# First attention: state product read ahead of the masks, folds moved into the tail, routing rows and scaled transposes written by ScalarE

## The chip, the cores and the metric

One Trainium2 chip, and one of its cores: the program runs on core 0 alone. The metric is the device time of one execution in microseconds. A profile of one execution stands beside the timed runs; its times are counted from the start of its span. The engines are named as in the profile: PE (TensorE matmul), PEld (TensorE's weight loads), DVE (VectorE), ACT (ScalarE), POOL (GpSimd), SP (SyncE). "DVEq" or "SPq" is that engine's sequencer. "L697" is line 697 of the kernel.

## The reference

The input x has four sequences of 1024 tokens with 128 features, in float32. Four residual blocks follow each other: a first attention, an expert block, a second attention, and the same expert block again.

```
x = x + attention_a(layernorm(x))          # 16 heads of 8, linear attention
x = x + ffn(layernorm(x))                  # 8 experts, the top 2 of each token
x = x + attention_b(layernorm(x))          # 16 heads, softmax with a distance bias
x = x + ffn(layernorm(x))

# attention_a, for each sequence, chunk by chunk of 128 tokens; q, k, v = silu(x @ W)
scores = (qi @ ki.T) * mask                # mask[i, j] = exp(-s * (i - j)) for i >= j, else 0
o      = scores @ vi + lam_q * (qi @ kv)   # kv is the running state, one 8 x 8 block per head
kv     = lam_c * kv + (ki * lam_k).T @ vi
# then a layer norm of o with gamma and beta, times a sigmoid gate, times Wo

# ffn: xn = layernorm(x) * g + b
abel   = gelu(xn @ abel_w + abel_b)
wdense = softmax of the two largest logits of xn @ gate_w
moe    = sum over experts of wdense * (gelu(xn @ w1 + b1) @ w2 + b2)
rot    = expm(gens[0]) @ expm(gens[1]) @ expm(gens[2])      # three 128 x 128 matrices
out    = x + abel * (1 - g) + (moe @ rot) * g               # g = sigmoid of a mix of both
```

## The kernel before, in words

The change touches the first attention alone, which runs from 28 us to some 310 us, and its hand-over to the first expert stage.

**Steps.** The 4 x 1024 tokens make 32 chunks of 128 tokens, eight to a sequence, and 8 parts of four chunks. The work is laid out in steps T from -4 to 31. In step T the core computes the scores of chunk T + 1, masks them, computes the values of chunk T, and updates the state by chunk T. Beside this, a list of small jobs for TensorE is spread over the steps (a_jobs). Each of the engines walks through the same steps in its own program, in an order written out by hand; they meet only at semaphores.

TensorE's order in step T (attn_a_tensor): the scores of chunk T + 1 (a_scores, L772), which need the masks of chunk T done; the state product "kv" (L811), in all steps but 7, 15, 23 and 31; the values of chunk T (a_values, L786 and L791); then the other jobs of the step. By T modulo 4 these are:

- 0: "cen" (centres the output of the part before) and "xt" (transposes the normalised input of the next part)
- 1: "k", "q", "v0" (projections of the next part)
- 2: "v1", "b", "var" (another projection; the output's bias part; its variance)
- 3: "a" (output projection) and "g" (gate)

Up to step 24 one or two jobs "ex" stand before them: products of the matrix exponential, whose results M and MT VectorE copies out (L243, L250). Later come "rot" and "b2", and "fold", eight products of four blocks each that multiply the experts' second weights by the rotation; ScalarE copies them (L596), SyncE stores them to the DRAM tensor w2f (L464), and the first expert stage loads them back as w2r (L1127). Last in a step come the routing jobs.

**Banks.** A job writes one of three PSUM banks, in turn. So a job can start only when the job three places before it in the list has been read by ScalarE or VectorE (a_read in a_tensor_job). L697 is the semaphore increment by which VectorE reports that it has read the state product.

**VectorE's order in step T** (attn_a_vector): the masks of chunk T + 1 (a_masks, L688, four products of 128 x 512 that read the scores from PSUM), the state (a_state: the product times a block mask, L696; the new state, L704), the normalisation of the next part's input (L676), the reads of M and MT and of "b", "var" and "a", and then the routing.

**Routing of the first expert stage.** Tokens are routed in units g = 0 to 5, of 8 tiles of 128 tokens (0 and 1) or of 4 tiles (2 to 5). A table (A_ROUTE) names the step of each piece: units 0 and 1 have their statistics in steps 12 and 20, and in steps 13 and 21 the roots (GpSimd, L925), the rows and the transposes. Unit 2 has its rows in step 25, unit 3 in step 28; 4 and 5 follow behind step 31. The pieces are: statistics and variances (VectorE), roots (GpSimd), normalised rows (route_normalise, L969: one VectorE operation for a tile of 128 x 128), "fx" (TensorE transposes the rows, L983, and VectorE writes them out scaled by the layer norm's gain and bias, L998, four tiles at once), "fa" (products with the abel and gate weights, L986; read by L1003 and L1004), the choice of two experts (route_choose, up to the gap of the two logits, L1033), a tanh of that gap (ScalarE, L1062), "fc" (counts, L990 and L991), ranks and weights (VectorE, L1048 to L1072), and the scatter of the rows to DRAM by indirect DMAs of GpSimd (L936), two for each tile. "fx" and "fc" take part in the order of the three banks as the other jobs do.

**ScalarE's order in step T** (attn_a_scalar): the copy of a part's output (L550) where one ends, a tanh of the routing, and the reads of those jobs that belong to it, in the order of the list: "xt" (L559), "k" (L563), "q" (four scaled copies, L569, and one more, L570), "v0" and "v1" (L576, L578), "g", "cen", "rot", "fold", "b2".

**The tail.** Behind step 31 stands a list DRAIN: cen, var, b, fx(4), a, fa(4), fc(4). GpSimd's order there mixes the scatters of unit 3 with the roots and the products of the output's gate (L516) and variance (L522). Then ScalarE loads another activation table (L1201), works through GELU and the residual (L1203) of units 0 to 4, takes the tanh of unit 5, and stores padding rows. VectorE finishes unit 5 and computes the table of tiles. SyncE loads the first tile (L1139) when the scatters, the padding rows, the weights and that table are complete.

Of the kernel before, what the change touches and what calls it, by code (L numbers as in the profile page):

```python
# [15 lines left out]
P = 128  # L16
# [102 lines left out]
def build(nc, I, out):  # L119
    SL = [float(x) for x in alibi_slopes()]  # L120
    ctx = ExitStack()
    with ctx:
# [48 lines left out]
        MR = sb("MR", [P, NT])  # L171
        MEAN = sb("MEAN", [P, NT])
# [38 lines left out]
        norm_row = sem("norm_row")  # L211
        norm_turned = sem("norm_rows_turned")
# [175 lines left out]
        FOLDS = {28: (0, 1, 2), 29: (3, 4), 30: (5, 6, 7)}  # L388
# [39 lines left out]
        DRAIN = [("cen", LAST), ("var", LAST), ("b", LAST), ("fx", 4, 0), ("a", LAST), ("fa", 4, 0), ("fa", 4, 1), ("fc", 4, 0)]  # L428
        A_ORDER = [j for T in range(FIRST_STEP, LAST_STEP) for j in a_jobs(T)] + DRAIN
        A_JOB = {j: at for at, j in enumerate(A_ORDER)}  # L430
        BY_SCALAR = ("xt", "k", "q", "v0", "v1", "g", "cen", "rot", "fold", "b2")
# [34 lines left out]
        def attn_a_gpsimd(e):  # L466
# [9 lines left out]
            for T in range(FIRST_STEP, LAST_STEP):  # L476
                n, k = divmod(T, GROUP)
                for g in a_route(T, "roots"):
                    roots(e, g)
                if k == 1 and n >= 1:  # L480
                    a_gate_o(e, n - 1)
                if k == 2 and n + 1 < PARTS:
                    a_read(e, "q", n + 1)
                    ql = QL[:, a_cols(n + 1)].rearrange("p (c n) -> p c n", n=P)
                    e.tensor_tensor(ql, ql, lamq[:, None, :].to_broadcast([P, GROUP, P]), ALU.mult).then_inc(a_ql, 1)
                    a_read(e, "v1", n + 1)
                    kn = KN[:, GROUP * ((n + 1) % 2):GROUP * ((n + 1) % 2) + GROUP, :]
                    e.tensor_tensor(kn, kn, lamk[:, None, :].to_broadcast([P, GROUP, P]), ALU.mult).then_inc(a_kn, 1)
                if k == 3 and n >= 1:
                    a_o_rstd(e, n - 1)  # L490
                if k == 3 and n + 1 < PARTS:
                    a_read(e, "g", n + 1)
                    if n >= 1:
                        a_done(e, "b", n - 1)
                    g_steps.add(e.tensor_scalar(GG[:, (n + 1) % 2, :], GT[:, :], gamT[:, 0:1], gamT[:, 0:1], ALU.mult, ALU.add))
                    e.tensor_scalar(GB[:, (n + 1) % 2, :], GT[:, :], betT[:, 0:1], betT[:, 0:1], ALU.mult, ALU.add).then_inc(a_gate, 1)
                if k == 3 and n + 2 < PARTS:
                    a_gpsimd_rstd(e, n + 2)
                for part in range(3):
                    for g in a_route(T, f"scatter{part}"):  # L500
                        scatter(e, g, part, 3)
            scatter(e, 3, 0, GROUP)
            roots(e, 4)
            a_gate_o(e, LAST)
            scatter(e, 3, 1, GROUP)
            a_o_rstd(e, LAST)
            scatter(e, 3, 2, GROUP)
            roots(e, 5)
# [19 lines left out]
        def attn_a_scalar(e):  # L528
# [4 lines left out]
            for T in range(FIRST_STEP, LAST_STEP):  # L533
# [3 lines left out]
                for g in a_route(T - 1, "choose"):  # L537
                    route_tanh(e, g)
                for j in a_jobs(T):
                    if j in A_SREAD:  # L540
                        a_scalar_read(e, j)
            a_copy_o(e, LAST)
            a_scalar_read(e, ("cen", LAST))
            route_tanh(e, 4)

# [6 lines left out]
        def a_scalar_read(e, j):  # L552
            kind, n = j
            b = a_bank(j)
            a_done(e, *j)
            if kind == "xt":
# [45 lines left out]
        def attn_a_vector(e):  # L602
# [10 lines left out]
            for T in range(FIRST_STEP, LAST_STEP):  # L613
                n, k = divmod(T, GROUP)
                if 0 <= T + 1 < CHUNKS:
                    a_masks(e, T + 1)
                if ("kv", T) in A_JOB:
                    a_state(e, T)
# [12 lines left out]
                for g in a_route(T, "normalise"):  # L631
                    for half in range(size_of(g) // GROUP):
                        route_normalise(e, g, half)
# [13 lines left out]
            route_normalise(e, 4, 0)  # L647
            a_vector_read(e, ("fx", 4, 0))
# [9 lines left out]
            route_normalise(e, 5, 0)  # L658
# [284 lines left out]
        def route_variances(e, g):  # L943
# [11 lines left out]
            e.sem_inc(r_stats, 1)  # L955

# [1390 lines left out]
```

## Time and profile before

| | us |
|---|---|
| three runs | 1364.78, 1370.85, 1371.83 |
| median | 1370.85 |
| the profiled execution | 1368.49 |
| its span | 1366.6 |
| first scores to first tile load | 28.4 to 340.3 |

Busy over the whole span: PE 1102.0 us (81%), DVE 786.6 (58%), ACT 761.8 (56%), POOL 398.8 (29%). In a row of the timeline the first number is the start, the second the time until the end of the last of the instructions that are merged in it, then engine, line, operation, output and inputs with their shapes and the count; the brackets say how long the engine had been idle and what released it. In the waits, "A <- B: x, n, m" says that A waited for B, x us in total, n times, m at the longest. The granted clock is given as a share: 1.00 is 2.4 GHz, 0.50 is 1.2 GHz.

### The profile page before, as it was taken

What the parts mean: (1) busy time and instruction counts of PE and PEld (TensorE: products, weight loads), DVE (VectorE), ACT (ScalarE), POOL (GpSimd) and SP (SyncE); (2) the same over time, 40 slices, a digit from 0 to 9 for tenths busy, and PEclk for the clock granted to TensorE, in tenths of its full rate; (3) what the DMA queues carried; (4) which work ended last, traced back from release to release, by engine and by line L of the source; (5) the groups of instructions that cost most, each with busy time, mean ns of one, the idle gap of its engine ahead of it and who ended that gap; (6) DMA issues with size and microseconds to landing.
All of it is one profiled execution on the core that took longest, in us unless ns stands there. A gap on an engine that the chain in (4) does not pass through costs nothing. (4 is left out here: it accounts for less than half of the span.)

```text
span 1366.6 us, 26362 instructions
## 1 busy us (share of the span) xinstructions
PE 1102.0 (81%) x8218; PEld 640.3 (47%) x8219; DVE 786.6 (58%) x2391; ACT 761.8 (56%) x1155; POOL 398.8 (29%) x387
## 2 busy tenths in 40 slices
PE   4898887862888983689999999999999863889880
PEld 2566555551777872222333233323333322778770
DVE  3768778765466546764345545554444534556446
ACT  2232222115454540478999888988899882454540
POOL 3223362754244442011001104110400522344431
PEclk9999898875899996799999999999999985999995
DMA  7010000126333335433300321032100134333336
GB/s 237 2 50 1 10 27 4 63 68 224 113 126 129 112 130 152 65 48 109 108 1 1 114 105 36 1 113 104 36 1 1 36 124 136 118 123 122 118 101 196
DMA packets 79051, 114.99 MB, mean 84 GB/s; under 512 B 14672, under 2 KB 53872, under 8 KB 78000
## 3 DMA queue, kind: packets, MB, share of 16 engines
q1 hardware_dynamic: 65888, 89.26, 20.1%
q0 software_dynamic: 9088, 20.00, 4.3%
q10 hardware_dynamic: 3984, 4.55, 1.7%
q8 instruction: 53, 0.87, 0.3%
q14 instruction: 38, 0.31, 0.1%
HBM read 56.39 MB, written 39.08 MB: 70 GB/s over the span
## 5 line engine op out<-in xcount | busy, mean ns | idle before, releaser
L2061 PE MATMUL pairC<-EX,V9b 128*9 128x512 f32 x2048 | 273.7, 607 | 4.5 <-DVEq L1988 2.0
L1189 POOL DMA_INDIRECT placed<-YG,DTI x156 | 152.4, 977 | 229.4 <-DVE YG L1318 197.6
L1734 ACT ACTIVATE EX<-pairA 128x1024 f32<-128x1024 f32 x171 | 179.0, 1047 | 21.2 <-DVE pairA L1947 14.1
L1734 ACT ACTIVATE EX<-pairJ 128x1024 f32<-128x1024 f32 x171 | 178.9, 1046 | 20.9 <-DVE pairJ L1947 14.6
L1734 ACT ACTIVATE EX<-pairB 128x1024 f32<-128x1024 f32 x170 | 177.9, 1046 | 21.7 <-DVE pairB L1947 17.2
L936 POOL DMA_INDIRECT routed<-XNR,DI x128 | 125.8, 982 | 194.5 <-DVE XNR L1072 159.6
L1422 PE MATMUL pairC<-w2r,HT 128*128 x1248 | 154.7, 277 | 3.9 <-issue 3.1
L1422 PEld LDWEIGHTS pairC<-w2r,HT 128*128 128x128 f32 x1248 | 149.3, 192 | 12.8 <-issue 10.2
L1214 ACT ACTIVATE XGT<-pairJ,lnbT,lngT 128x256 f32<-128x256 f32 x78 | 44.0, 564 | 146.0 <-PE pairJ L1405 146.0
L1255 ACT ACTIVATE HT<-pairA,WT 128x256 f32<-128x256 f32 x208 | 85.3, 471 | 60.8 <-PE pairA L1412 60.5
L1412 PE MATMUL pairA<-XGT,WT 128*128 128x256 f32 x416 | 102.7, 391 | 0.0
L1405 PE MATMUL pairJ<-ident,XG 128*128 128x128 f32 x156 | 33.9, 301 | 67.6 <-DMA WT<-W 67.4
L1412 PEld LDWEIGHTS pairA<-XGT,WT 128*128 128x128 f32 x416 | 77.2, 196 | 9.1
L1301 DVE TENSOR_TENSOR DT<-XG,HOT 128x32 f32<-128x32 f32 x78 | 15.1, 193 | 104.8 <-issue 68.2
L1309 DVE TENSOR_TENSOR YT<-pairC,b2all 128x256 f32<-128x256 f32 x78 | 33.1, 425 | 66.2 <-PE pairC L1422 60.8
L2049 PE MATMUL pairJ<-QB,KAb 32*128 32x512 f32 (+3 forms) x256 | 52.7, 407 | 7.8 <-DVE KBb L1895 6.4
L2061 PEld LDWEIGHTS pairC<-EX,V9b 128*9 128x9 f32 x2048 | 30.6, 88 | 60.5 <-issue 38.6
L1405 PEld LDWEIGHTS pairJ<-ident,XG 128*128 128x128 f32 x156 | 17.8, 146 | 85.6 <-issue 49.2
L925 POOL TENSOR_TENSOR RR<-VAR,half 128x8 f32<-128x8 f32 (+1 forms) x11 | 24.6, 2234 | 113.2 <-DVEq L955 113.2
L688 DVE TENSOR_TENSOR PA<-pairJ,maskT 128x512 f32<-128x512 f32 x64 | 41.1, 684 | 25.2 <-PE pairA L772 24.0
L2049 PE MATMUL pairA<-QB,KAb 32*128 32x512 f32 (+3 forms) x258 | 52.7, 403 | 1.5 <-ACT EX L1734 1.4
L2049 PE MATMUL pairB<-QB,KAb 32*128 32x512 f32 (+3 forms) x254 | 51.7, 402 | 1.4 <-ACT EX L1734 1.4
(360 smaller groups left out, 2059.5 us busy)
## 6 DMA issues: line engine op xcount, KB each, us to landing
WT<-W SPq DMA_DIRECT2D x78, 258.0 KB, 2.4
XG<-routed SPq DMA_DIRECT2D x78, 144.0 KB, 2.3
O<-placed SPq DMA_DIRECT2D x6, 1056.0 KB, 10.0
QB<-spreadQ SPq DMA_DIRECT2D x12, 512.0 KB
KAb<-spreadK SPq DMA_DIRECT2D x12, 512.0 KB
spreadQ<-QS SPq DMA_DIRECT2D x9, 512.0 KB, 5.0
spreadK<-QS SPq DMA_DIRECT2D x9, 512.0 KB, 5.1
W<-in_w_dram SPq DMA_DIRECT2D x2, 2048.0 KB, 8.6
```

The source lines that it names most:

```text
L688: e.tensor_tensor(PA[:, T % 2, s, :], bank[s], maskT[:, R * s:R * s + R, :].rearrange("p h n -> p (h n)"), ALU.mult).then_inc(a_masked, 1)
L936: e.indirect_dma_start(out=routed, out_offset=bass.IndirectOffsetOnAxis(ap=places_of(g)[:, t, x:x + 1], axis=0), in_=rows_of(g)[:, t, :], ...
L1189: e.indirect_dma_start(out=placed, out_offset=bass.IndirectOffsetOnAxis(ap=DTI[:, k, a:a + 1], axis=0), in_=YG[:, k, a, :], in_offset=None ...
L1214: e.activation(XGT[:, k, :], bank[k % 2][:, 0:TILE], ACT.Identity, bias=lnbT[:, 0:1], scale=lngT[:, 0:1]).then_inc(self.xt.sem, 1)
L1255: e.activation(HT[:, k, c, :], pairs[k % 2][:, c * TILE:(c + 1) * TILE], ACT.Gelu, bias=WT1[:, k, DF + c:DF + c + 1]).then_inc(self.hevac. ...
L1309: e.tensor_tensor(YT[:, :, :], bank[6 + k % 2][:, 0:TILE].rearrange("p (a n) -> p a n", n=P), b2all[:, bass.ds(x, 1), :].to_broadcast([P, ...
L1405: last = e.transpose(bank[k % 2][:, a * P:(a + 1) * P], XG[:, k, a, 0:P], ident[:, :])
L1412: e.matmul(pairs[k % 2][:, c * TILE:(c + 1) * TILE], WT1[:, k, c * P:(c + 1) * P], XGT[:, k, :], start=True, stop=True).then_inc(self.hjob ...
L1422: last = e.matmul(y, HT[:, k, c, a * P:(a + 1) * P], w2r[:, bass.ds(x * FC + c, 1), :].rearrange("p a n -> p (a n)"), start=(c == 0), stop ...
L1734: e.activation(EX[:, N % 6, :], pairs3[N % 3][:, :], ACT.Exp).then_inc(b_exp, 1)
L2049: last = e.matmul(pairs3[N % 3][:, 512 * x + a - lo:512 * x + z - lo], m[rows, s, g * P:(g + 1) * P], QB[i % 2][rows, s, a:z], start=True, ...
L2061: last = e.matmul(bank[6 + U % 2][PART * r:PART * r + D + 1, :], VB[:, i % 2, g, R * s + r, :], EX[:, (2 * T + r // 2) % 6, 512 * (r % 2): ...
```

## The change

Four things change, all in the first attention.

1. VectorE reads the state product and updates the state before it masks the scores of the next chunk.
2. The folds 5, 6 and 7 leave step 30. Fold 5 goes behind "cen" in the tail, 6 and 7 behind the last "fa". "a" now stands ahead of "fx" there.
3. The rows of units 0 to 5 are written by ScalarE, one ACTIVATE for a tile, with a new per-token bias MB = -mean x root that VectorE computes. The scaled copy of the transposes, "fx", is read by ScalarE too in units 0 to 4; that of unit 5 stays with VectorE. In ScalarE's program the rows stand directly ahead of the first "fx" read of their unit, behind the other reads of the step; those of unit 5 stand behind the tanh of unit 4.
4. In the tail GpSimd takes the gate, the roots of unit 4 and the variance root first, and then the scatters of unit 3, with the roots of unit 5 between the second and the third of them.

```diff
         norm_row = sem("norm_row")
+        r_scaled = sem("r_rows_scaled")
...
-        FOLDS = {28: (0, 1, 2), 29: (3, 4), 30: (5, 6, 7)}
+        FOLDS = {28: (0, 1, 2), 29: (3, 4)}
...
-        DRAIN = [("cen", LAST), ("var", LAST), ("b", LAST), ("fx", 4, 0), ("a", LAST), ("fa", 4, 0), ("fa", 4, 1), ("fc", 4, 0)]
+        DRAIN = [("cen", LAST), ("fold", 5), ("var", LAST), ("b", LAST), ("a", LAST), ("fx", 4, 0), ("fa", 4, 0), ("fa", 4, 1),
+                 ("fold", 6), ("fold", 7), ("fc", 4, 0)]
...
-        BY_SCALAR = ("xt", "k", "q", "v0", "v1", "g", "cen", "rot", "fold", "b2")
+        BY_SCALAR = ("xt", "k", "q", "v0", "v1", "g", "cen", "rot", "fold", "b2", "fx")
...
+            a_gate_o(e, LAST)
+            roots(e, 4)
+            a_o_rstd(e, LAST)
             scatter(e, 3, 0, GROUP)
-            roots(e, 4)
-            a_gate_o(e, LAST)
             scatter(e, 3, 1, GROUP)
-            a_o_rstd(e, LAST)
+            roots(e, 5)
             scatter(e, 3, 2, GROUP)
-            roots(e, 5)
             scatter(e, 3, 3, GROUP)
             scatter(e, 4)
...
+                if T == 2 * GROUP:
+                    e.wait_ge(w_late, 16 * len(late_loads))
                 for j in a_jobs(T):
+                    if j[0] == "fx" and j[2] == 0:
+                        route_rows(e, j[1])
                     if j in A_SREAD:
                         a_scalar_read(e, j)
             a_copy_o(e, LAST)
-            a_scalar_read(e, ("cen", LAST))
+            for j in DRAIN:
+                if j[0] == "fx":
+                    route_rows(e, 4)
+                if j in A_SREAD:
+                    a_scalar_read(e, j)
             route_tanh(e, 4)
+            route_rows(e, 5)
...
+            if kind == "fx" and n and j[2] == 0:
+                a_done(e, *[x for x in A_ORDER if x[0:2] == ("fa", n - 1)][-1])
             a_done(e, *j)
-            if kind == "xt":
+            if kind == "fx":
+                e.activation(XTR[:, 512 * j[2]:512 * j[2] + 512], b, ACT.Identity, bias=lnbT[:, 0:1], scale=lngT[:, 0:1]).then_inc(a_sread, 1)
+            elif kind == "xt":
...
+                if ("kv", T) in A_JOB:
+                    a_state(e, T)
                 if 0 <= T + 1 < CHUNKS:
                     a_masks(e, T + 1)
-                if ("kv", T) in A_JOB:
-                    a_state(e, T)
...
                 for g in a_route(T, "normalise"):
-                    for half in range(size_of(g) // GROUP):
-                        route_normalise(e, g, half)
+                    route_scale(e, g)
...
-            route_normalise(e, 4, 0)
-            a_vector_read(e, ("fx", 4, 0))
+            route_scale(e, 4)
...
-            route_normalise(e, 5, 0)
+            route_scale(e, 5)
...
+        def route_scale(e, g):
+            ts = tiles_of(g)
+            e.wait_ge(r_rstd, g + 1)
+            pass_wait(e)
+            v_steps.add(e.scalar_tensor_tensor(out=MR[:, ts], in0=MEAN[:, ts], scalar=-1.0, in1=RR[:, 0, ts], op0=ALU.mult, op1=ALU.mult))
+            v_steps.chain(e, e.tensor_scalar(RR[:, 0, ts], RR[:, 0, ts], 1.0, None, ALU.add))
+            e.scalar_tensor_tensor(out=MB[:, ts], in0=MEAN[:, ts], scalar=-1.0, in1=RR[:, 1, ts], op0=ALU.mult, op1=ALU.mult).then_inc(r_scaled, 1)
+
+        def route_rows(e, g):
+            ts = tiles_of(g)
+            e.wait_ge(r_scaled, g + 1)
+            before = r_rows(g, r_buffer(g))
+            if before and not r_offset(g):
+                e.wait_ge(r_scattered[r_buffer(g)], 16 * before)
+            for t in range(size_of(g)):
+                at = ts.start + t
+                ins = e.activation(rows_of(g)[:, t, 0:P], X[:, at, :], ACT.Identity, bias=MB[:, at:at + 1], scale=RR[:, 1, at:at + 1])
+                if t % GROUP == GROUP - 1:
+                    ins.then_inc(r_xn, 1)
```

## Rows read from the trace of the kernel before

**Rows 1.** Busy time by stretch: PE, PEld, DVE, ACT, POOL busy (instructions), granted clock, DMA, GB/s.

```profile
90.00:145.00 55.00, 50.97 (x495) 35.66 (x496) 42.30 (x111) 13.20 (x31) 15.18 (x13) 0.95 0.10 32
```

**Rows 2.** Waits of the first attention: who, for whom; total us, times, longest.

```profile
PE pairC L829 <- DVEq L697: 7.4, 3, 4.8
...
PE pairC L847 <- DVEq L697: 0.7, 1, 0.7
...
DVE PA L688 <- PE pairA L772: 24.0, 18, 3.5
```

**Rows 3.** Timeline of step 10: start, us, engine, operation, [idle before, releaser].

```profile
98.87 0.49 PE L811 MATMUL pairC<-VP,KN 128*128 128x128 f32 x2
...
99.01 1.29 DVE L688 TENSOR_TENSOR PA<-pairJ,maskT 128x512 f32<-128x512 f32 x2 [2.49 <-PE pairA L772]
...
101.41 0.28 DVE L696 TENSOR_TENSOR KVN<-pairC,blk 128x128 f32<-128x128 f32 x1
...
102.17 0.59 DVE L250 COPY_PREDICATED M<-act_i,pairB 128x384 f32<-128x384 int32 x1
...
102.81 0.97 PEld L838 LDWEIGHTS pairB<-Woa,GB 128*128 128x128 f32 x8 [0.22 <-DVE M L250]
...
104.69 0.70 PE L772 MATMUL pairJ<-QP,KT 32*128 32x512 f32 x2
```

**Rows 4.** Timeline of step 2.

```profile
50.47 1.28 DVE L688 TENSOR_TENSOR PA<-pairA,maskT 128x512 f32<-128x512 f32 x2
...
52.50 0.70 PE L772 MATMUL pairJ<-QP,KT 32*128 32x512 f32 x2
```

**Rows 5.** Timeline of step 16 and the start of step 17.

```profile
151.47 1.29 DVE L688 TENSOR_TENSOR PA<-pairJ,maskT 128x512 f32<-128x512 f32 x2
...
154.27 2.08 PE L829 MATMUL pairB<-OT,cen 128*128 128x512 f32 x2 [4.50 <-DVEq L697]
...
155.48 0.58 DVE L250 COPY_PREDICATED M<-act_i,pairC 128x384 f32<-128x384 int32 x1
...
157.91 1.22 PE L772 MATMUL pairJ<-QP,KT 32*128 32x512 f32 x2
```

**Rows 6.** Busy time by stretch, at the start of step 17.

```profile
157.90:160.00 2.10, 2.10 (x10) 0.59 (x9) 1.68 (x10) 0.05 (x1) 0.91 (x1) 0.50 0.00 0
```

**Rows 7.** Timeline: one row of step 13, three of step 21.

```profile
123.68 1.44 DVE L704 SCALAR_TENSOR_TENSOR KV<-KV,lamc,KVN 128x128 f32<-128x128 f32 x1 [0.16 <-DVE KVN L696]
...
199.76 2.14 DVE L969 TENSOR_SCALAR XNR<-X,MEAN,RR 128x128 f32<-128x128 f32 x8
...
202.26 0.66 PE L983 MATMUL pairC<-ident,XNR 128*128 128x128 f32 x4 [0.62 <-ACT QL L570]
...
202.34 0.48 ACT L578 ACTIVATE VP<-pairB 128x128 f32<-128x128 f32 x2
```

**Rows 8.** Timeline of step 30 and the values of step 31.

```profile
280.04 1.29 DVE L688 TENSOR_TENSOR PA<-pairJ,maskT 128x512 f32<-128x512 f32 x2
...
282.83 1.88 PE L847 MATMUL pairB<-rot,w2raw 128*128 128x128 f32 x8 [2.84 <-DVEq L697]
...
288.01 1.08 PE L791 MATMUL pairB<-PA,VP 128*32 128x128 f32 x32
```

**Rows 9.** Timeline of the tail, up to the first tile load.

```profile
290.82 1.13 DVE L734 SCALAR_TENSOR_TENSOR X<-pairC,orstd,X 128x128 f32<-128x128 f32 x4
...
308.44 0.16 DVE L1033 TENSOR_TENSOR gap<-C 128x4 f32<-128x4 f32 x1
...
308.86 1.28 ACT L1201 ACT_TABLE_LOAD   x1
...
311.06 0.59 SPq L1127 DMA_DIRECT2D w2r<-w2f  x1
...
311.12 3.17 ACT L1203 ACTIVATE X<-X,MR,RR 128x128 f32<-128x128 f32 x8
...
324.39 0.19 ACT L1062 ACTIVATE TW<-gap 128x4 f32<-128x4 f32 x1
...
340.32 0.41 SPq L1139 DMA_DIRECT2D XG<-routed  x1
```

More of the change, by code:

```diff
@@ L171, in build @@
         MR = sb("MR", [P, NT])
+        MB = sb("MB", [P, NT])
         MEAN = sb("MEAN", [P, NT])
@@ L552, in a_scalar_read @@
         def a_scalar_read(e, j):
-            kind, n = j
+            kind, n = j[0], j[1]
             b = a_bank(j)
+            if kind == "fx" and n and j[2] == 0:
+                a_done(e, *[x for x in A_ORDER if x[0:2] == ("fa", n - 1)][-1])
             a_done(e, *j)
-            if kind == "xt":
+            if kind == "fx":
+                e.activation(XTR[:, 512 * j[2]:512 * j[2] + 512], b, ACT.Identity, bias=lnbT[:, 0:1], scale=lngT[:, 0:1]).then_inc(a_sread, 1)
+            elif kind == "xt":
                 if n >= 2:
```

## The prediction

> **What bounds the kernel now.** I read the busy times by stretch first [rows 1]. In the first attention TensorE and VectorE are both busy most of the time and neither is full: 51.0 and 42.3 of 55 us. They hand work to each other inside each of the 32 chunk steps, so the waits count, not the shares. ScalarE is busy only 13.2 of the same 55 us. Behind the last step a chain of routing operations runs until the expert stage loads its first tile at 340.3 [rows 9]. The change lies before that; what follows should only shift.
>
> The list of waits [rows 2] shows what the change aims at. Seven rows of TensorE, of which the first and the last stand there, name the signal that VectorE has read the state product (L697): nine waits, 7.4 + 4.5 + 2.8 + 2.6 + 2.6 + 1.4 + 0.7 = 22.0 us. The third row is the opposite wait: VectorE idle before the masks because the scores are not there, 24.0 us in 18 places. Four of those lie in steps without a state product (0, 7, 15, 23), 14 in steps with one.
>
> **State before masks.** Two kinds of step have to be told apart.
>
> Kind one: VectorE waits for the scores. Step 10 is the pattern [rows 3]. The masks start at 99.01. The state product ends at 99.36 and, with a signal of 0.1, is read at 99.45 at the earliest. Reading it first starts VectorE's whole queue 0.44 later, and the exponential's copy M (L250), behind both, moves from 102.17 to 102.6. TensorE's job "b" (L838) began at 102.81, just after M's copy: M held it, and M is read behind masks and state in either order. So the next scores move from 104.69 to 105.13, 0.44 slower. Of the 14 steps, eight (5, 9, 10, 11, 14, 18, 19, 22) have a job bound by M like this: 8 x 0.44 = 3.5. Step 6 loses 0.3 (only its last job is bound), steps 1, 26 and 29 nothing, since TensorE's own work there reaches further than the later masks; step 21 is counted below. Steps 2 and 3 are short, 4.45 us. In step 2 the masks ended at 51.75 and the next scores began at 52.50 [rows 4]; with 0.44 and the state's own 0.76 (101.41 to 102.17 in rows 3) ahead of them the masks end at 52.95 and the scores follow at 53.1: 0.6 each, 1.2. Together +5.0. The ends: 0, if TensorE has slack that I don't see, and 14 x 1.2 = 17, if each delay of the masks came through whole. I take 5.0 because step 10's rows, which eight steps repeat, show neither.
>
> Kind two: VectorE comes late, with the state product long finished. Here waits could vanish. In step 16 [rows 5] "cen" waited 4.50 until 154.27, since the masks ran from 151.47 and the product was read behind them. With the new order it starts near 151.9. But the job after it needs M's copy (155.48 to 156.06) and started right behind it, and the one after that needs the copy MT behind M. VectorE's work up to M is the same in both orders, so the next scores stay at 157.91. Steps 13, 17, 20 and 24 are alike. In step 27 the rank is read behind the residual update anyway; in 25 and 28 the rows of the routing come next, on ScalarE. Only step 30 pays. So of the 22.0 us I take 0 in the loop, with the ends 0 and -19.2 (22.0 less step 30's 2.8, which is in the tail's sum).
>
> **Rows and scaled transposes on ScalarE.** One row costs ScalarE 3.17/8 = 0.40 us (the same form of instruction, at 311.12 [rows 9]), VectorE 2.14/8 = 0.27 [rows 7]. VectorE saves 3.8 us of work in each of steps 13 and 21, but the end is not decided there. In step 21 TensorE's second transpose waited for ScalarE's evacuations of "q" and ran from 202.26 to 202.92; VectorE's rows had been ready since 201.90. Now the eight rows stand behind "v0" in ScalarE's queue. v0 ends at 202.82, now 203.1 (the later start of kind one); rows to 206.3, the second transpose to 207.05. The scores leave at 207.05 instead of 202.85: +4.2. Step 13 is the same, except that its state update took 1.44 us instead of some 0.35 [rows 7]; the new order puts it elsewhere, so 1.1 may come back: +3.0. In steps 25 and 28, with four rows, the rows' difference (1.6 less 1.1) and a signal give 0.6 each: 1.2. Together +8.4. The ends: 0, if the rows were covered by something that I misread, and 14, if v0 itself came late by another 2 us in the two long steps (2 x 6.2 and 1.6).
>
> TensorE then stands idle for some 4 us before those transposes. After such a wait in step 16 the granted clock was 0.50, its lower level (1.2 GHz) [rows 6], against a mean of 0.95 between 90 and 145 us [rows 1], and a pair of score products took 1.22 at 157.91 against 0.70 at 104.69 [rows 3, 5]. With the second pair the scores are 1.0 longer. I add that in steps 13 and 21: +2.0, ends 0 and 3.
> The Trainium skill (TensorE: Matmul & The Clock Gate, "Part 1: The HAM clock gate") states that the gate passes half the pulses once TensorE has been idle. By it these two steps pay the term; were it not so, the sum would be 2.0 smaller.
> The Trainium skill (SBUF — State Buffer, "SBUF: two separate sides") states that VectorE and GpSimd share a port pair, and that one of them blocks the other for a whole instruction. By it the 1.1 of step 13 is such a block, and could also move on to another operation and be paid again: 1.1 more.
>
> **Folds and the tail.** I write times here as if the loop had not shifted. Step 30 loses three folds, among them the one that waited 2.84 until 282.83 [rows 8]. The values of step 31 then need only the masks: at 283.4 instead of 288.01. VectorE has the rank and weights of group 3 (3.0 us) behind its reads at 284.3, so its residual update at 290.82 [rows 9] comes at 287.3: 3.5 earlier. The statistics, "var" and "b" follow 3.5 earlier. Moving "a" ahead of "fx", and GpSimd's gate and roots ahead of the scatters, takes out more: rows on ScalarE end at 294.7, the transposes are scaled by 296.6, the logits' product ends near 298.1, and the gap of the choice is ready at 302.0 instead of 308.44: 6.4 earlier.
> But what decides group 5 changes. ScalarE loaded its table right after group 4's tanh, at 308.86, and then worked without a hole (GELU and residual of five groups) until the tanh of group 5 at 324.39; VectorE's last weights, GpSimd's last scatter and the first tile follow from that. Now ScalarE writes four rows of group 5 between tanh and table load. They wait for the scale, 1.6 to 1.8 behind the gap, and take 1.6: the table load is at 305.4, 3.5 earlier, not 6.4. Group 4's scatter ends long before. So the tail gives -3.5; ends 0 and -7.
> The two late folds are copied near 303 and stored by 306. The load of the expert weights waits for them, and so W2's load, at 311.06 before [rows 9], comes one or two us later. It has over 15 us to the first tile: 0. Were that cover gone, it would be 1 to 2 us.
>
> **Sum.** The profiled execution took 1368.5 us: 1368.5 + 5.0 + 8.4 + 2.0 - 3.5 = 1380.4. The median of the three runs, 1370.85, is 2.4 above the profiled one; between 1380.4 and 1382.8 I write 1381.
>
> **Rivals.**
> A, faster. The nine waits are paid back: 22.0 off. For it: they are TensorE's largest waits, and TensorE is the busiest engine. Against: M's copy right behind them in step 16. It decides if TensorE's jobs behind M are not held. Then 1368.5 - 22.0 + 8.4 - 0.7 (the tail without step 30's wait) = 1354.
> B, no change. The rows hide: "k" is evacuated 2.5 us earlier in steps 13 and 21, so ScalarE may be through before TensorE wants the rows. Against: their place in the queue is behind v0, and q's product waits for M. 1368.5 + 5.0 - 3.5 = 1370.
> C, slower still. The tail gives nothing because the late folds or the rows of group 5 hold ScalarE up, and the weights' loads land after the tiles are wanted: 1380.4 + 3.5 + 4 = 1388. Against: 15 us of cover.
>
> **Chances.** Forecast 0.58, A 0.15, B 0.22, C 0.05. One measurement of this kernel tells about 0.5% (6.9 us) from no change. Faster is A, 0.15; same is B, 0.22; slower is the forecast and C, 0.63. The forecast's own range is 1374 to 1389. The range I give goes from B's lower side past C, 1364 to 1391, and leaves out A.
>
> **What would show it.** L697 gone from TensorE's waits except in single steps, with M's copies or ScalarE in its place. VectorE's waits for scores turned into waits for the state product, 0.4 longer. Step 10 longer than its 6.9 us; steps 13 and 21 longer by 3 to 5 us than their 13.1 and 11.0, with TensorE waiting for rows from ScalarE. The last masks 12 to 19 us later than 280.04, and from them to the first tile load 4 to 5 us less than now, 60.3. It is wrong if steps 10, 13 and 21 keep their length, or if the tail shrinks by 7.

## The result and the profile after

The changed kernel takes 1385.24 us, the median of 4 runs (1382.89 to 1387.52), beside 1371.11 us for the kernel before in the same session (1364.78 to 1371.83). The ratio is 1.0115, its 95% interval 1.0083 to 1.0147. So it is slower by about 14 us. The forecast said slower, 1381 us. The sign and the kind of the losses came as told, but several sizes did not.

The first view is the list of waits of TensorE in the changed kernel from 20 to 300 us (engine, target, line, then the releaser: us in all, times, longest).

```profile
PE pairC L1017 <- ACT XNR L987: 9.6, 4, 4.4
PE pairB L1017 <- ACT XNR L987: 7.9, 2, 4.4
PE pairC L832 <- DVE M L252: 7.8, 3, 3.9
...
PE pairC L836 <- DVE M L252: 3.4, 2, 1.9
...
PE pairB L832 <- DVE M L252: 3.2, 1, 3.2
...
PE pairC L843 <- DVEq L711: 2.1, 1, 2.1
PE pairB L843 <- DVEq L711: 2.1, 1, 2.1
```

This answers [rows 2]. The signal of the state product (now L711) was waited for 22.0 us in nine places; 4.4 are left, 0.2 of it at the counts "fc". In their place stand waits for M's copies (L252), 14.7 us against 2.5 before, and 17.5 us for rows that ScalarE writes (L987). The waits that vanished from the list have given way to the next ones.

The second view is the timeline of step 13 of the changed kernel (start, us, engine, line, operation, and in brackets the idle time before it with its releaser). It answers [rows 7].

```profile
127.50 0.17 DVE L977 SCALAR_TENSOR_TENSOR MB<-MEAN,RR 128x8 f32<-128x8 f32 x1
...
130.91 0.48 ACT L594 ACTIVATE VP<-pairC 128x128 f32<-128x128 f32 x2
131.23 3.21 ACT L987 ACTIVATE XNR<-X,MB,RR 128x128 f32<-128x128 f32 x8
...
133.06 1.09 PE L1017 MATMUL pairB<-ident,XNR 128*128 128x128 f32 x4 [4.36 <-ACT XNR L987]
...
134.57 1.09 PE L1017 MATMUL pairC<-ident,XNR 128*128 128x128 f32 x4 [0.43 <-ACT XNR L987]
...
135.59 1.22 PE L786 MATMUL pairJ<-QP,KT 32*128 32x512 f32 x2
```

The scale that the rows need was there at 127.67. The rows start at 131.23, behind v0 in ScalarE's queue, TensorE stands idle for 4.36 us, and the scores behind it run at the lower clock (1.22, as in [rows 5], not 0.70).

The table puts the length of each step, from its scores to the next scores, beside the forecast. All are differences between the two profiled executions.

| steps | forecast | measured |
| --- | --- | --- |
| 13, 21 (eight rows) | +4.0, +5.2 | +2.5, +4.6 |
| 14, 22 (behind them) | +0.4, +0.4 | +1.8, +1.4 |
| 25, 28 (four rows) | +0.6, +0.6 | +1.7, +1.4 |
| 26, 29 (behind them) | 0, 0 | +2.1, +2.1 |
| 2, 3, 6, 7 | +0.6, +0.6, +0.3, 0 | +1.4, +0.4, +1.2, +1.6 |
| 5, 9, 10, 11, 18, 19 | +0.4 each, 2.6 | +0.3, -0.6, +0.3, +0.3, +0.8, +0.3: 1.4 |
| all others | 0 | -0.2 |
| loop in all | +15.4 | +23.3 |
| last scores to first tile load | -3.5 | -3.5 (64.99 to 61.53) |

The loop lost 23.3 us, 7.9 more than forecast; the tail gave what was forecast. Of the loop's loss, 1.2 in step 17 and 2.1 in step 26 may be no effect of the change: see ahead of e1. The small sum of "all others" hides +0.4, -0.3, -0.5, +0.7, +1.2, -1.1, -0.3 and -0.3 in steps 0, 1, 8, 16, 17, 20, 24 and 27. The first scores left 2.3 us earlier, which is not shown to be an effect of the change: over the profiles of all kernels here they leave between 26.1 and 28.4. The rest of the kernel took 1.0 less: 23.3 - 3.5 - 2.3 - 1.0 = 16.5, the difference of the spans (1366.6 to 1383.1).

### The profile page after: what moved, and what is told of

Its sections match the earlier page's. It is cut to its first block and busy times, and to the rows that moved or that the text cites. A ratio compares the mean times of both kernels' runs of the same rounds, so it can differ in the third digit from the quotient of the medians.

```text
span 1383.1 us, 26373 instructions
## 1 busy us (share of the span) xinstructions
PE 1110.7 (80%) x8218; PEld 643.7 (47%) x8219; DVE 773.2 (56%) x2358; ACT 779.5 (56%) x1194; POOL 398.8 (29%) x387
## 5 line engine op out<-in xcount | busy, mean ns | idle before, releaser
L1768 ACT ACTIVATE EX<-pairJ 128x1024 f32<-128x1024 f32 x171 | 179.0, 1047 | 19.2 <-DVE pairJ L1981 13.3
L1343 DVE TENSOR_TENSOR YT<-pairC,b2all 128x256 f32<-128x256 f32 x78 | 33.1, 425 | 61.7 <-PE pairC L1456 56.5
L2083 PE MATMUL pairA<-QB,KBb 32*128 32x512 f32 (+3 forms) x212 | 46.2, 432 | 7.1 <-ACT EX L1768 6.9
```

The lines of the kernel that those rows point to most:

```text
L1343: e.tensor_tensor(YT[:, :, :], bank[6 + k % 2][:, 0:TILE].rearrange("p (a n) -> p a n", n=P), b2all[:, bass.ds(x, 1), :].to_broadcast([P, ...
L1768: e.activation(EX[:, N % 6, :], pairs3[N % 3][:, :], ACT.Exp).then_inc(b_exp, 1)
L2083: last = e.matmul(pairs3[N % 3][:, 512 * x + a - lo:512 * x + z - lo], m[rows, s, g * P:(g + 1) * P], QB[i % 2][rows, s, a:z], start=True, ...
```

## Experiments

All step lengths below are from one profiled execution each, and differences are against the kernel before unless another is named. The kernels were timed in several sessions, each beside the kernel before, whose median lay between 1368.97 and 1371.11; so a difference of 1 or 2 us between two experiments tells nothing. Some steps have changing lengths even where the code up to them is the same. Step 26 of the kernel before, then of e3, whose edit begins behind it (columns: stretch, us, busy us of each engine with instructions, granted clock, DMA share, GB/s):

```profile
241.90:248.70 6.80, 6.80 (x75) 5.50 (x74) 4.72 (x11) 1.00 (x4) 2.76 (x3) 0.98 0.04 11
```

```profile
241.10:249.95 8.85, 8.85 (x75) 6.60 (x74) 4.72 (x11) 1.00 (x4) 2.76 (x3) 0.74 0.03 8
```

The instructions are the same 75, and the granted clock is 0.98 or 0.74. Steps 1 and 17 vary too, by up to 2.3 and 1.5 us. Differences in these three steps are not read as an effect of an edit. Steps 8 and 9 vary by some 1.3 and 1.1 us among the kernels with the masks first, and step 13 by 0.95 among e3, e5 and e8, so the +0.3 or -0.6 of step 9 says nothing either.

The loop of e11 (below) is that of the changed kernel, and so its profile is a second look at it: the loop is 22.5 longer than before, against 23.3. The same steps are long, but single ones differ: step 2 takes 4.84 us and not 5.84, step 26 7.76 and not 8.93, step 28 13.37 and not 12.70, step 29 6.68 and not 7.71.

**e1, the order alone.** The kernel before, with

```
+                if ("kv", T) in A_JOB:
+                    a_state(e, T)
                 if 0 <= T + 1 < CHUNKS:
                     a_masks(e, T + 1)
-                if ("kv", T) in A_JOB:
-                    a_state(e, T)
```

> The kernel before with one edit: VectorE reads the state product ahead of the masks in every step. My theory (the step lengths add up, masks late where VectorE waits for scores, M's copy binds elsewhere): about +5 to +8 us, 1376 to 1379, with steps 2 and 6 more than a microsecond longer because the state update now runs beside GpSimd's product of QL, and steps 10, 11, 19 each 0.3 to 0.4 longer. Rival (the waits for the state product are paid back, and the loss of the whole change is all from the rows): 17 to 22 us less, 1349 to 1354. Second rival (the order neither gives nor costs): 1371.

Measured: 1373.44 us against 1369.47, ratio 1.0034 (1.0011 to 1.0056), so +4.0 us by the medians; the loop of the profile is 6.8 longer, 4.4 without steps 1 and 26. That is less than the +5 to +8 that I had expected. Steps 2, 3, 9, 10, 11, 14, 18, 19 and 22 are each 0.32 to 0.40 longer, steps 6 and 7 1.2 and 1.5; step 13 is 1.7 shorter. I had expected step 2 to lose more than a microsecond, and it lost 0.4: there the update began 0.2 ahead of GpSimd's product, and took 0.35. The rival of the paid-back waits falls: of the late steps 16, 17, 20, 24 and 27 only step 20 is shorter, by 0.6.

**e2, the rows and scaled transposes alone.** ScalarE writes them, as in the changed kernel; order, folds and drain are those of the kernel before. On ScalarE:

```
+                    if j[0] == "fx" and j[2] == 0:
+                        route_rows(e, j[1])
```

> The kernel before with one edit: ScalarE writes the rows of all groups 0 to 5 and the scaled transposes of groups 0 to 4; order, folds and drain as before. My theory: +8.4 for the transposes that wait for the rows, and for the lower clock not 2.0 but about 4, since the steps after all four row steps are longer; behind the loop the four rows of group 5 put ScalarE's table load 2 us later. In all +12 to +15, 1383 to 1386. Rival (the rows hide beside other work and the order causes the loss): within 2 us of before.

Measured: 1390.01 us, ratio 1.0158 (1.0129 to 1.0188), +20.5, more than either theory gave. Steps 13 and 21 are 4.5 and 4.2 longer, 14 and 22 1.6 and 2.1, 25 and 28 2.0 and 2.1, 29 1.1; the tail is 4.0 longer, not 2. The rows don't hide.

**e3, folds and tail alone.** The kernel before, with

```
-        FOLDS = {28: (0, 1, 2), 29: (3, 4), 30: (5, 6, 7)}
+        FOLDS = {28: (0, 1, 2), 29: (3, 4)}
```

and the new drain and GpSimd order.

> The kernel before with one edit: three folds moved out of step 30 into the drain, the job a ahead of fx, and GpSimd's gate and roots ahead of the scatters; all rows and scaled transposes stay on VectorE, masks first. My theory (group 4's gap comes some 6 us earlier and ScalarE's table load follows right behind its tanh, with no rows of group 5 between them): 5 to 7 us less, 1364 to 1366. Rival (the tail's gain is fixed at 3.5 by the residual update): 1367.5. Second rival (the late folds hold the expert weights' load): no change, 1371.

Measured: 1364.16 us, ratio 0.9967 (0.9949 to 0.9986), -5.3. From the last scores to the first tile load it is 59.8 us, 5.2 less than 65.0. This part of the change alone is faster than both kernels.

**e4, the changed kernel with the masks first again**, the diff of e1 taken back.

> The changed kernel with one edit undone: masks ahead of the state product again; rows on ScalarE and the new tail are kept. If the order alone costs 5 to 8 and the parts add up: 1377 to 1380 against 1385 with the order changed. If the order pays once the rows are on ScalarE (the waits for the state product would come back): 1385 or more.

Measured: 1379.63 us, ratio 1.0086 (1.0055 to 1.0117): 5.6 less than the changed kernel's 1385.24, or 4.0 by the two ratios to the kernel before. The two intervals overlap; the step lengths show the loss in the same steps as e1. The order costs about as much with the rows on ScalarE as without. The parts +4.0, +20.5 and -5.3 make 19, the whole is 14; from e2 to e4 the tail's edit takes 7.3 us off the stretch behind the last scores (69.0 to 61.7) and not 5.2, which is 2 of the difference. The rest is within the intervals.

**e5, M's copy ahead of the masks.** On e3's kernel:

```
+                early = T in (16, 17, 20, 24)
+                if early:
+                    if ("kv", T) in A_JOB:
+                        a_state(e, T)
+                    if k == 0:
+                        a_normalise(e, n + 1)
+                    for job in a_jobs(T):
+                        if job in A_VREAD and job[0] == "ex":
+                            a_vector_read(e, job)
                 if 0 <= T + 1 < CHUNKS:
                     a_masks(e, T + 1)
```

> The tail-only kernel (masks first, all rows on VectorE, new tail) with one edit: in the late steps 16, 17, 20 and 24 VectorE does the state product, the next part's normalisation and the reads of M and MT all ahead of the masks. Forecast's reason (M's copy behind the state product holds TensorE, VectorE's work up to the scores is what decides): the waits of TensorE at cen and v0 in these steps vanish, but the masks now end last and hold the scores, so each of the four steps keeps its length within 1 us: 1361 to 1366 in all, against 1364 for the tail-only kernel. Rival A in its best form (the waits are paid back once M is no longer behind): 3 to 4 us shorter in each of the four steps, 1349 to 1353.

Measured: 1366.43 us, ratio 0.9959 (0.9934 to 0.9984), not told apart from e3's. Steps 16 and 24 are 1.1 shorter, step 20 is 0.7 longer. The steps right behind them got longer: step 21 by 1.6 and step 25 by 1.1. The first fence is the list of TensorE's waits between 140 and 280 us, the second the timeline of step 16.

```profile
PE pairJ L798 <- DVE PA L714: 5.8, 4, 2.4
...
PE pairC L855 <- DVEq L723: 2.4, 1, 2.4
PE pairB L855 <- DVEq L723: 2.1, 1, 2.1
```

```profile
150.40 1.41 PE L855 MATMUL pairB<-OT,cen 128*128 128x512 f32 x2 [2.12 <-DVEq L723]
...
152.24 1.12 PE L844 MATMUL pairC<-ident,XN 128*128 128x128 f32 x4 [0.44 <-DVE M L252]
...
153.96 1.28 DVE L714 TENSOR_TENSOR PA<-pairA,maskT 128x512 f32<-128x512 f32 x2
...
155.30 1.22 PE L798 MATMUL pairJ<-QP,KT 32*128 32x512 f32 x2 [1.19 <-DVE PA L714]
```

The wait at cen fell from the 4.50 of [rows 5] to 2.12, M held TensorE for only 0.44, and then the scores waited for the masks, which now end last. So in these steps neither the state product nor M's copy is the bound but, to within the 1.1 us that steps 16 and 24 gained, the sum of VectorE's work up to the scores. The order chooses which wait shows it.

**e6, work for TensorE while it waits for the rows.** On e4's kernel, in TensorE's job fx:

```
+                if kind == "fx" and n < 4 and j[2] == 0:
+                    for _ in range(3):
+                        e.matmul(b, ident[:, :], maskT[:, 0:R, :].rearrange("p h n -> p (h n)"), start=True, stop=True)
```

> The masks-first kernel (rows and scaled transposes on ScalarE, new tail) with one addition: ahead of the transposes of groups 0 to 3 TensorE does three products of 128x512 whose result nobody reads, in the time in which it waits for the rows. If the lower clock after that wait is a cost of its own: the steps after the row steps (14, 22, 26, 29: +1.7, +2.1, +1.3, +1.1 against before) go back to their old lengths, and the row steps themselves lose about 1 each where transposes and scores ran at the lower clock: 6 to 10 us less than 1379.6, 1370 to 1374. If the wait for the rows alone is the cost: no change or, with the added work, 1379 to 1382.

Measured: 1378.47 us, ratio 1.0068 (1.0041 to 1.0095); by the medians that is 1.2 less than e4, and the intervals overlap, so the total doesn't settle it. The 6 to 10 of the first theory was not seen in it. The profiled execution is the fastest of e6's four (1374.60), so its span, 5.0 shorter than e4's, doesn't settle it either. Single steps do. The two fences show step 14 of e4 and of e6 (columns as above).

```profile
133.62:144.18 10.56, 10.56 (x94) 8.21 (x93) 5.96 (x14) 1.50 (x4) 2.23 (x2) 0.82 0.01 2
```

```profile
132.81:141.65 8.84, 8.84 (x94) 7.37 (x93) 5.91 (x14) 1.50 (x4) 2.23 (x2) 1.00 0.01 2
```

TensorE is busy all the time in both, with the same 94 instructions. The granted clock is 0.82 in one and 1.00 in the other, and the step takes 10.56 and 8.84 us; in the kernel before it took 8.84. Steps 22 and 29 return to their old lengths likewise (8.84 and 5.63). In the four row steps and the four behind them e4 is 19.2 us longer than the kernel before, e6 11.3: the added products take off 7.9, or 6.5 without step 26. This is one profile, but the long steps are seen in more: the changed kernel, e2, e4, e9 and e11 all have step 14 longer by 1.6 to 2.2, step 22 by 1.4 to 2.1 and step 29 by 1.0 to 2.1, and e6 has none of the three. What stays is mostly the wait itself. In step 25 the added products did harm: the rows were written at 248.03, and the transposes began at 249.04, when the products were through.

**e7, another place for the rows.** On e3's kernel:

```
-            for at, T in (... ("normalise", 13), ("fx", 13), ("fa", 14), ...
+            for at, T in (... ("normalise", 13), ("fx", 14), ("fa", 15), ...
+                for g in a_route(T, "normalise"):
+                    if g in (0, 1):
+                        route_rows(e, g)
```

the last three lines at the end of ScalarE's step.

> The tail-only kernel with one edit: ScalarE writes the rows of groups 0 and 1 at the end of steps 13 and 21, and their transposes move one step later (14 and 22), the logits' products to 15 and 23; VectorE scales the transposes and writes the rows of groups 2 to 5. If only the place in the queue makes the rows dear: steps 13 to 15 and 21 to 23 together are no longer than in the kernel before (+-1 us), or up to 2 us shorter since VectorE has less to do: 1361 to 1365. If rows on ScalarE cost in any place (v0, v1 or the gate of the next part late behind them): 3 us or more longer in each of the two stretches, 1370 or more.

Measured: 1362.57 us, ratio 0.9939 (0.9918 to 0.9960), 7.6 less than before. Steps 13 to 15 are 0.9 shorter together, 21 to 23 0.7. The timeline of its steps 13 and 14:

```profile
127.90 0.41 ACT L594 ACTIVATE KN<-pairC 128x256 f32<-128x256 f32 x1
...
128.16 0.48 ACT L596 ACTIVATE VP<-pairC 128x128 f32<-128x128 f32 x2
...
128.48 3.21 ACT L998 ACTIVATE XNR<-X,MB,RR 128x128 f32<-128x128 f32 x8
...
133.31 0.63 PE L1028 MATMUL pairB<-ident,XNR 128*128 128x128 f32 x4
```

The rows stand in the same place behind v0 and take the same 3.21 us, but nobody waits for them any more: the transposes follow with no idle time in front. The price in the changed kernel was that TensorE wanted them at once. The later place has a small price of its own: steps 16 and 24, behind the later logits, are 0.6 longer each, which takes back most of what steps 13 to 15 and 21 to 23 gave. Most of the 7.6 is the tail's edit, which e7 has from e3 (5.3).

**e8, only the scaled transposes on ScalarE.** On e3's kernel, where the jobs "fx" of groups 0 to 4 are now read by ScalarE

```
-        FX_SCALAR = ()
+        FX_SCALAR = (0, 1, 2, 3, 4)
```

and VectorE writes the rows as before (`route_normalise`).

> The tail-only kernel with one edit: the scaled transposes of groups 0 to 4 are written by ScalarE, the rows stay on VectorE. My theory (the rows' 3.2 us behind v0 are the cost, the transposes hardly): steps 13, 21, 25, 28 no more than 0.5 us longer each than before: 1364 to 1367. Rival (the transposes' evacuation on ScalarE holds the next transposes or the logits): 2 us or more in steps 13, 14, 21 and 22, 1370 or more.

Measured: 1362.57 us, ratio 0.9948 (0.9926 to 0.9970). Steps 13, 14, 21 and 22 have e3's lengths within 1 us. With the rows on VectorE the transposes' evacuation on ScalarE costs nothing that can be seen; what is left for the loss of e2 is the rows. The rows alone, in their early place and with VectorE reading the transposes, were not run.

**e9, masks first in steps 2 and 6 alone.** On the changed kernel:

```
+                early = T not in (2, 6)
-                if ("kv", T) in A_JOB:
+                if early and ("kv", T) in A_JOB:
                     a_state(e, T)
                 if 0 <= T + 1 < CHUNKS:
                     a_masks(e, T + 1)
+                if not early and ("kv", T) in A_JOB:
+                    a_state(e, T)
```

> The changed kernel with the masks put back ahead of the state product in steps 2 and 6 alone. If the state update (L718) is long there because it runs beside GpSimd's product of QL (L488): it takes 0.35 us again in both, step 2 is back at 4.45 us and step 6 at 6.17 (1.39 and 1.22 less), and step 7, which follows at the lower clock, loses up to its 1.56: 1381 to 1384 against 1385. If the coincidence is a chance one: L718 stays at 1.35 in one of the two, and the steps shorten by 0.3 to 0.6 each: 1384.5.

Measured: 1383.90 us, ratio 1.0111 (1.0086 to 1.0135), not told apart from 1385.24 by the total. Steps 2, 6 and 7 are back at 4.45, 6.13 and 5.12 us, 4.2 less in sum. First step 2 of the changed kernel, then of e9:

```profile
47.80 1.27 POOL L488 TENSOR_TENSOR QL<-QL,lamq 128x512 f32<-128x512 f32 x1 [12.94 <-ACT QL L586]
...
47.88 1.35 DVE L718 SCALAR_TENSOR_TENSOR KV<-KV,lamc,KVN 128x128 f32<-128x128 f32 x1 [0.16 <-DVE KVN L710]
...
49.15 1.27 DVE L702 TENSOR_TENSOR PA<-pairJ,maskT 128x512 f32<-128x512 f32 x2
```

```profile
49.27 1.28 POOL L488 TENSOR_TENSOR QL<-QL,lamq 128x512 f32<-128x512 f32 x1 [13.09 <-ACT QL L586]
...
49.45 1.28 DVE L705 TENSOR_TENSOR PA<-pairA,maskT 128x512 f32<-128x512 f32 x2
...
51.09 0.35 DVE L721 SCALAR_TENSOR_TENSOR KV<-KV,lamc,KVN 128x128 f32<-128x128 f32 x1 [0.16 <-DVE KVN L713]
```

The update takes 1.35 us while GpSimd's product runs and 0.35 apart from it, and it ends with GpSimd's instruction (47.88 + 1.35 = 49.23, against 47.80 + 1.27 = 49.07). With the masks first, GpSimd's product falls beside the masks, which keep their 1.28. The block of step 6 is there in all three profiles with the new order in that step (the changed kernel, e1 and e11); that of step 2 came in the changed kernel's alone. In e1 and e11 the update began 0.2 ahead of GpSimd's product, took 0.35, and step 2 was 4.85 and 4.84 us. Against e11 the gain of e9 in steps 2, 6 and 7 is 3.2 and not 4.2. By the Trainium skill (SBUF — State Buffer, "SBUF: two separate sides") one of the two engines keeps the shared port pair for a whole instruction and the other blocks; the trace agrees, with these numbers.

**e10, later rows and work for TensorE in steps 16 and 24.** On e7's kernel:

```
+            if kind == "cen" and n in (3, 5):
+                for _ in range(4):
+                    e.matmul(bank[4][:, P:4 * P], ident[:, :], maskT[:, 0:3, :].rearrange("p h n -> p (h n)"), start=True, stop=True)
```

> The kernel with the rows of groups 0 and 1 at the end of ScalarE's steps 13 and 21 (measured at 0.994 of before), with one addition: ahead of the job cen in steps 16 and 24, where TensorE waits 5.1 us for the state product, it does four products of 128x384 whose result nobody reads. If the lower clock behind that wait costs something: the pair of score products takes 0.70 instead of 1.22 us and steps 16 and 24 are about 1 us shorter each, also steps 17 and 26 by up to 1: 2 to 4 us less, 1358.5 to 1361. If VectorE's late masks and copies decide the end of these steps anyway: no change, 1362.5.

Measured: 1357.98 us, ratio 0.9915 (0.9893 to 0.9937). It has the lowest median of the study, 11 us under before. But where the products were meant to help they didn't: step 16 is 0.2 shorter than in e7 and step 24 unchanged, though the score products behind them ran at full clock.

```profile
154.01 0.70 PE L790 MATMUL pairJ<-QP,KT 32*128 32x512 f32 x2
```

The first tile load starts at 331.1, in e7 at 330.8. The profiled spans (1356.0 and 1363.3) differ behind it, where the kernels are the same, and the two intervals overlap. Whether e10 is faster than e7 is unclear.

**e11, the last four rows back on VectorE.** On the changed kernel, behind the loop alone:

```
+        ROWS_SCALAR = (0, 1, 2, 3, 4)
...
-            route_rows(e, 5)
+            if 5 in ROWS_SCALAR:
+                route_rows(e, 5)
...
-            route_scale(e, 5)
+            route_rows_of(e, 5)
```

where `route_rows_of` lets VectorE write the rows of a group that is not in the list.

> The changed kernel with one edit: the four rows of group 5, behind the loop, are written by VectorE again; everything else stays. The forecast took the tail's gain as 3.5 and not 6.4 because these rows stand between ScalarE's tanh of group 4 and its table load. If that is right, the table load follows the tanh within 0.4 us instead of 2.8, and the stretch from the last scores to the first tile load is 2 to 3 us shorter than 61.5: 58.5 to 59.5, 1382 to 1383.5 in all against 1385. If the residual update fixes the tail, as the stretch ahead of it does: 61 to 62 and 1385.

Measured: 1384.99 us, ratio 1.0103 (1.0053 to 1.0152), too wide for the total to tell; the 1382 to 1383.5 was not seen. The stretch from the last scores to the first tile load is 58.6 us against 61.5. ScalarE in the changed kernel, then in e11:

```profile
324.19 0.20 ACT L1096 ACTIVATE TW<-gap 128x4 f32<-128x4 f32 x1
...
325.29 1.65 ACT L987 ACTIVATE XNR<-X,MB,RR 128x128 f32<-128x128 f32 x4 [0.90 <-DVE MB L977]
...
326.95 1.28 ACT L1235 ACT_TABLE_LOAD   x1
```

```profile
324.26 0.21 ACT L1108 ACTIVATE TW<-gap 128x4 f32<-128x4 f32 x1
...
324.49 1.28 ACT L1247 ACT_TABLE_LOAD   x1
```

## Why the prediction was right, and where it was not

**State before masks, +5.0.** Right in sign and nearly in size, in part by luck. e1 gave +4.0 by the medians, and by the forecast's own terms it should give 3.9, since the 1.1 that comes back in step 13 was booked under the rows. The step of 0.44 per delayed mask was seen as 0.32 to 0.40. (The forecast speaks of 14 steps and names 15; the 5.0 doesn't change by it, its upper end would be 18.) "Steps 2 and 3 ... 0.6 each" were 0.4 each in e1. "Step 6 loses 0.3" left out that the state update moves beside GpSimd's product of QL; it took 1.35 instead of 0.35 there, step 6 lost 1.2, and step 7, for which nothing was forecast, ran partly at the lower clock (granted 0.74 against 1.00) and took 1.6 more. The forecast named that such a block could move and be paid again, but put it in no step; e9 shows 3.2 to 4.2 us for steps 2, 6 and 7. In e1 most of these losses were made good by steps 13, 20 and 25, which were 1.7, 0.6 and 0.7 shorter. The same sort of block seems to fall on the normalisation of step 16, which took 1.85 us against 1.11 before, while GpSimd wrote OG. First the kernel before, then the changed one:

```profile
154.46 1.11 DVE L676 TENSOR_SCALAR XN<-X,amv,arstd 128x128 f32<-128x128 f32 x4
```

```profile
160.60 1.26 POOL L519 TENSOR_TENSOR OG<-OD,GG 128x512 f32<-128x512 f32 x1 [4.67 <-ACT OS L606]
160.86 1.85 DVE L690 TENSOR_SCALAR XN<-X,amv,arstd 128x128 f32<-128x128 f32 x4
```

That is the 0.7 by which step 16 missed its forecast of 0. The profiles of e1, e9 and e11 have 1.86 in the same place, with GpSimd's product begun 0.3 ahead, and step 16 is 0.7 longer in each; in e4, with the masks first, the two lie apart and it takes 1.11. No run moved this pair alone.

**No waits paid back.** Right, but the reason was half of it. "M's copy right behind them" names the wait that comes next; e5 put M ahead as well, and the scores then waited for the masks. The bound of these steps is, to within 1.1 us, VectorE's work from the end of the choice to the scores.

**Rows, +8.4.** Right that they cost and why, for steps 13 and 21: with most of the clock taken out and the masks first, e6 has them 3.6 and 3.8 longer. The forecast had 4.2, and 3.0 in step 13 for the 1.1 that the order gives back there. The mis-sized term is "In steps 25 and 28 ... 0.6 each". It counted only the difference in the rows' own time and forgot what it had used for steps 13 and 21, the place in ScalarE's queue behind q and v0:

```profile
250.99 2.42 ACT L585 ACTIVATE QP<-pairB,rmask 128x512 f32<-128x512 f32 x4 [0.26 <-PE pairB L836]
...
254.03 0.48 ACT L594 ACTIVATE VP<-pairC 128x128 f32<-128x128 f32 x2
254.34 1.69 ACT L987 ACTIVATE XNR<-X,MB,RR 128x128 f32<-128x128 f32 x4
...
256.17 1.09 PE L1017 MATMUL pairC<-ident,XNR 128*128 128x128 f32 x4 [4.36 <-ACT XNR L987]
```

This is step 25 of the changed kernel. The scale was ready at 253.35, the rows started a microsecond later, and TensorE idled 4.36. In e4 steps 25 and 28 are 1.9 and 2.2 longer, in e6 2.7 and 1.4. The returned 1.1 of step 13 was right in kind, since its update takes 0.35 again, but more came back: e1's step 13 is 1.7 shorter than before, and the changed kernel's 2.0 shorter than e4's. That is why step 13 came out at +2.5 and not +4.0, though the clock cost more than was forecast. Where the rest of it comes from no run shows.

**The lower clock, +2.0.** The mechanism was right and the size wrong by a factor of three or four: e6 gave 6.5 to 7.9 in its profile. The forecast slowed only the two score products behind the transposes in steps 13 and 21. The clock stayed down further into the next step, its state product, values and projections, and it fell as well behind the waits of steps 25 and 28, which the forecast did not count.

```profile
135.64 0.80 PE L825 MATMUL pairC<-VP,KN 128*128 128x128 f32 x2
...
136.23 0.63 PE L800 MATMUL pairB<-QL,KV 128*128 128x128 f32 x2
...
136.79 1.34 PE L805 MATMUL pairB<-PA,VP 128*32 128x128 f32 x32
```

These rows are of step 14 in e4; in e6 they take 0.49, 0.39 and 1.08. By the Trainium skill (TensorE: Matmul & The Clock Gate, "Part 1: The HAM clock gate") the gate passes half the pulses after idle time and all of them after activity; the granted clocks 0.82 and 1.00 of the same step agree.

**The tail, -3.5.** Right, and for the reason given: the rows of group 5 stand between the tanh and the table load, and e11 without them gained 2.9 more, as the difference between 3.5 and 6.4 had it. Counted from the last scores, the gap of the choice came 5.7 us earlier and the table load 2.9 (6.4 and 3.5 were forecast). The weights' copy w2r came 1.5 us later, "one or two" as forecast. It was started 24.3 us ahead of the first tile load, before 29.3 [rows 9], and the cover held.

**Signs.** VectorE's waits for scores did turn into waits for the state product: 57 us of them, and 2.1 left before the masks. Two of the signs missed. Step 13 is 2.5 longer and not 3 to 5, and the last masks start at 301.78, 21.7 us later and not 12 to 19. From them to the first tile load it is 4.2 us less, as forecast.

**Rivals.** A fell with e1 and e5, B with e2, C with the tail's measured -3.5. The time came out 4 us above the forecast: in the profiled executions 7.9 more in the loop and 3.3 less at the two ends, for which nothing was forecast. That the ends took some of the loop's miss back is luck. The measured 1385 lies nearer to C's 1388 than to 1381, but not for C's reason: the loss sits in the loop, and the tail gave its gain.

## What to carry to other kernels

Work moved to an idle engine costs by its place in that engine's queue and by how soon its reader wants it, not by its length: the same 3.21 us of rows cost over 4 us a step where their reader followed at once, and next to nothing where it came a step later (e2, e7). When a wait is taken off an engine, add up the work of the engine that releases it before you count a gain; if the sum is the same in both orders, the end hardly moves (e5). Count an idle stretch of TensorE twice, as the wait and as the work behind it at the lower clock, on into the next step, unless another engine's work ends that step (e10).

## What the runs showed of the hardware

With three products of 128x512 in a wait of 3.7 us the granted clock was 1.00 in the step behind it, and 0.82 without them (e4, e6). A VectorE update of 0.35 us stretched to 1.35 when it began 0.08 us behind a GpSimd instruction of 1.27, and kept its 0.35 when it began 0.2 ahead (e1, e11); masks beside the same instruction kept their 1.28. A step of the same 75 instructions, with TensorE busy throughout, took 6.80 us at a granted clock of 0.98 and 8.85 at 0.74 (step 26); what decides the clock there the runs don't say.
